# A four-layer graph network on one core: edge programs written out, attribute sums moved to other stages, denominators by one-hot products

## The chip, the cores and the metric

One core of a Trainium2 chip. The metric is the device time of one execution in microseconds (us), of which less is better. All engines' programs are written by hand, with semaphores between them.

## The reference

`x` has 100,000 rows of 128 features; 25,000 edges go from `src` to `dst`. Four layers, each with a residual and a normalisation of rows over the 128 features (`LN`):

```
x = LN(x + relu(segment_sum(norm * sum_b comp[etype,b] * (x[src] @ weight[b]), dst) + bias))      # 8 bases
x = LN(x + segment_sum(edge_weight * x[src], dst) @ W.T + b)
agg = mean of edge_attr (96 wide) over edges grouped by src
h = relu([x, agg] @ W1 + b1) @ W2 + b2;  h = h * sigmoid(h @ Wa + ba)
x = LN(x + relu([x, h] @ W3 + b3) @ W4 + b4)
att = sigmoid(relu(relu((x[src] - x[dst]) @ V1 + c1) @ V2 + c2));  den = segment_sum(att, src)
x = LN(x + segment_sum(att / den[src] * x[src], dst))
```

## The kernel before

Edges are worked in G = 50 turns of 4 tiles (J = 4) of up to 128 edges. Most tiles and signals have two slots, so a turn waits for the turn two before it. Each engine runs its own program, mostly a hardware loop over pairs of turns, with step functions that each engine defines under the same names. A sum over equal indices is made within a turn first: a matrix of equal indices, times the rows (`totals`); all but one of the equal edges are sent to dummy rows, and GpSimd then adds the rows into a table in DRAM by indirect DMAs (`add`, L655), one per tile. Turns of additions to one table follow each other only when the earlier have landed.

- Stage 0 (`edges_0`): GpSimd gathers x[src] (L651), SyncE saves it to `xsrc`. TensorE spreads the indices (`spread`, L1510), VectorE compares them for `dst` (L948) and ScalarE for `src`, VectorE masks them (L967), TensorE counts earlier equal ones, and VectorE makes the unique rows `uniq` (L956 to L960). ScalarE's queue fills the table `agg0`, 1 MB per turn.
- Stage 1 (`edges_1`): messages of the first layer. TensorE multiplies by 8 bases (`product`), VectorE and ScalarE weight each with its coefficient, VectorE reduces 8 to 1 (`message`, L1006), `totals` sums them, ScalarE copies (L1356) and GpSimd adds to `agg0`. SyncE fills `agg1` and `attr`.
- Stage 2 (`edges_2`): GpSimd gathers `agg0` rows, adds the edge attributes to `attr`, and adds the second layer's messages to `agg1`. VectorE's part starts at L1062 and ScalarE ends it at L1386.
- Node stage: 196 tiles of 512 rows, the third layer. It is not touched.
- Stage 3 (`attention`): GpSimd gathers x[src] and x[dst]; the attention's sums `den` are collected in PSUM by products with one-hot columns (L1188, L1192, L1703).
- Stage 4: `den` is written to DRAM, GpSimd gathers it per edge (L808), two turns at a time; messages are summed and added to the table `x3`.
- Final stage: normalisation of all rows, written out without a loop.

Before each indirect group the GpSimd program copies the indices from their table to a small slot (`index`, L645), since a loop has no fixed columns.

## Time and profile before

| | us |
|---|---|
| median of 3 runs | 6236.21 |
| lowest, highest | 6232.47, 6308.33 |
| profiled execution | 6227.07 |
| its span | 6225.3 |
| stage 0 (to the last unique rows) | 0 to 335 |
| stage 1, first addition to the last's landing | 389 to 1073.5 |
| stage 2 | 1073.5 to 2204 |
| node stage | 2204 to 4588 |
| stage 3 | 4588 to 5150 |
| stage 4, from its first addition | 5192 to 5872.6 |
| final stage | 5872.6 to 6225.3 |

The profiled execution is 1.8 us longer than its span and 9 us under the median. Stages follow each other on GpSimd and on SyncE's queue, so the time is the sum of the stages; within a stage the engine or the chain with the longest turn sets its length.

### The profile page before, as it was taken

To read this page: it belongs to the slowest core of one execution; us is meant where nothing else is said; L and a number is where in the kernel's file an instruction comes from. 1 tells how busy PE (TensorE), PEld (TensorE's weight loads), DVE (VectorE), ACT (ScalarE), POOL (GpSimd) and SP (SyncE) were. 2 spreads that over 40 slices of the span, in tenths; PEclk is the share of its full clock that TensorE was granted. 3 is DMA by queue.
4 is the path that set the end of the run, shared out by engine and by line. 5 is a ranking of instruction groups with operands and counts; after the bars stand their busy time and mean duration, and the time that the engine had idled before them with its cause. 6 is when DMAs were issued, how large, how long until landed. Compare 5 with 4: busy or idle time off the path is not lost.

```text
span 6225.3 us, 97726 instructions
## 1 busy us (share of the span) xinstructions
PE 4425.1 (71%) x22541; PEld 3225.0 (52%) x22541; DVE 4202.0 (67%) x11448; ACT 2682.9 (43%) x5457; POOL 4146.4 (67%) x8224
## 2 busy tenths in 40 slices
PE   3468887655555569999999999999978784433200
PEld 3457776555555546666666666666644443333200
DVE  5868887433333369999999999999943432222377
ACT  5857776333333235555555555555521110000166
POOL 5644444777777767777777777777777776777644
PEclk6589999777777789999999999999988987666655
DMA  6755554333333333333333333333312222332388
GB/s 199 273 198 167 174 175 100 56 53 53 51 52 53 45 97 105 104 104 104 104 104 104 104 105 105 106 105 106 102 51 71 71 70 37 39 40 36 91 306 290
DMA packets 393109, 671.21 MB, mean 108 GB/s; under 512 B 108710, under 2 KB 216209, under 8 KB 367953
## 3 DMA queue, kind: packets, MB, share of 16 engines
q1 hardware_dynamic: 238736, 517.13, 24.4%
q0 software_dynamic: 147200, 101.90, 12.6%
q10 hardware_dynamic: 7104, 51.47, 2.1%
q8 instruction: 19, 0.31, 0.0%
q14 instruction: 50, 0.40, 0.0%
HBM read 349.47 MB, written 320.82 MB: 108 GB/s over the span
## 4 chain that ended last, share of the span: by engine, by line
POOL 23%; DVE 21%; issue 12%; PE 3%; DMA 2%; POOLq 1%; ACT 1%; DVEq 1%; SPq 0%; ACTq 0%
DVE vb L1121 6%; POOL x L655 5%; DVE stq L1078 4%; DVE big L1111 4%; POOL fb L651 3%; POOL fa L651 3%; POOL den_e L808 2%; DMA row<-x 2%; POOL py L751 2%; DVE x2s L1135 2%; ACT big L1476 1%; PE yB L1482 1%; DVE big L1157 1%; POOL pc L744 1%; DVE t L1093 1%
## 5 line engine op out<-in xcount | busy, mean ns | idle before, releaser
L655 POOL DMA_INDIRECT agg<-fd,ui x400 | 620.3, 1551 | 392.8 <-ACT fd L1356 240.6
L1482 PE MATMUL bk<-fc,big 128*128 128x128 f32 x3200 | 440.4, 303 | 503.1 <-DVE fc L1220 395.1
L1482 PE MATMUL yB<-big,w 128*128 128x512 f32 x1568 | 736.2, 592 | 0.0
L1482 PEld LDWEIGHTS bk<-fc,big 128*128 128x128 f32 x3200 | 422.2, 217 | 535.6 <-issue 466.4
L1062 DVE SCALAR_TENSOR_TENSOR fe<-fb,fa 128x512 f32<-128x512 f32 x50 | 34.6, 692 | 636.3 <-DMA fb<-agg,gi 622.8
L1425 ACT CAST xh<-bk 128x512 fp32r<-128x512 f32 x196 | 114.9, 586 | 781.9 <-PE bk L1515 781.9
L1515 PE MATMUL bk<-ident,fc 128*128 128x128 f32 x400 | 88.5, 361 | 507.0 <-DVE fc L1070 437.1
L1121 DVE SCALAR_TENSOR_TENSOR vb<-va,nry,fc 128x128 f32<-128x128 f32 x784 | 420.2, 594 | 15.3 <-issue 15.0
L1482 PE MATMUL yA<-agT,w1a 96*128 96x512 f32 x784 | 420.1, 617 | 0.7 <-issue 0.7
L1482 PEld LDWEIGHTS yB<-big,w 128*128 128x128 f32 x1568 | 295.6, 189 | 222.5 <-issue 188.2
L1482 PEld LDWEIGHTS bk<-w4s,prod 128*128 128x128 f32 x3136 | 380.2, 192 | 21.9 <-ACT prod L1439 5.2
L1482 PE MATMUL bk<-w4s,prod 128*128 128x128 f32 x3136 | 381.8, 275 | 3.6 <-ACT prod L1439 3.6
L655 POOL DMA_INDIRECT x<-fd,ui x200 | 316.0, 1580 | 95.4 <-issue 46.8
L1006 DVE TENSOR_REDUCE fc<-prod 128x128 f32<-128x1024 f32 x200 | 378.9, 1935 | 0.5 <-ACT prod L1342 0.5
L655 POOL DMA_INDIRECT attr<-ag,ui x200 | 315.0, 1575 | 93.0 <-POOL ui L645 47.2
L1407 ACT ACTIVATE big<-yA,b1c 128x512 f32<-128x512 f32 x392 | 248.4, 685 | 279.2 <-PE yA L1482 279.2
L1703 PE MATMUL yA<-big,sl 128*128 128x512 f32 (+1 forms) x800 | 318.5, 557 | 28.2 <-DVE sl L1192 28.2
L771 POOL TENSOR_TENSOR fd<-x2s,b4b 128x512 f32<-128x512 f32 x196 | 335.3, 1711 | 0.9 <-DVE t L1093 0.9
L928 DVE TENSOR_SCALAR big<-bk,m 128x512 f32<-128x512 f32 x400 | 272.0, 741 | 86.9 <-PE bk L1510 80.6
L1313 ACT ACTIVATE big<-absd 128x512 f32<-128x512 f32 (+1 forms) x600 | 328.9, 623 | 3.2
L1515 PEld LDWEIGHTS bk<-ident,fc 128*128 128x128 f32 x400 | 58.4, 183 | 519.3 <-DVE fc L1070 446.3
L1418 ACT ACTIVATE fe<-t,nbias,nry 128x128 f32<-128x128 f32 x784 | 320.2, 479 | 10.7 <-POOL nbias L756 10.7
(246 smaller groups left out, 13129.8 us busy)
## 6 DMA issues: line engine op xcount, KB each, us to landing
agg<-row ACTq DMA_DIRECT2D x49, 1024.0 KB
agg<-row SPq DMA_DIRECT2D x49, 1024.0 KB
fa<-in_x_dram SPq DMA_DIRECT2D x196, 256.0 KB, 2.6
fb<-agg SPq DMA_DIRECT2D x196, 256.0 KB, 2.9
fc<-agg SPq DMA_DIRECT2D x196, 256.0 KB, 3.6
x<-fe SPq DMA_DIRECT2D x196, 256.0 KB, 2.1
out_dram<-big SPq DMA_DIRECT2D x49, 1024.0 KB, 4.8
attr<-zeros SPq DMA_DIRECT2D x49, 776.0 KB
```

Source lines behind the costliest of these rows:

```text
L651: nc.gpsimd.indirect_dma_start(tiles[j], None, tab, bass.IndirectOffsetOnAxis(idx[:, j:j + 1], 0)).then_inc(done, 16)
L655: nc.gpsimd.indirect_dma_start(tab, bass.IndirectOffsetOnAxis(idx[j], 0), tiles[j], None, compute_op=ALU.add).then_inc(done, 16)
L771: nc.gpsimd.tensor_tensor(fd[:, tr.s, :, :], x2s[:, tr.s, :, :], b4b[:, :, :], ALU.add).then_inc(qn["x2b"][tr.s], 1)
L928: last = nc.vector.tensor_scalar(out4[:, k, :], bank, m[:, tr.s, k, field:field + 1], None, ALU.is_equal)
L1006: nc.vector.tensor_reduce(fc[:, tr.s, j, :], prod[:, j % 2, :, :].rearrange("p b f -> p f b"), AX.X, ALU.add).then_inc(q1["msg"][tr.s], 1)
L1078: last = nc.vector.bn_stats(place[:, j, :], v[:, j, :])
L1111: last = nc.vector.tensor_tensor(rr[:, tr.s, 2 + k, :], rr[:, tr.s, k, :], att_b[:, tr.s, :], ALU.mult)
L1121: last = nc.vector.scalar_tensor_tensor(vb[:, tr.s, j, :], va[:, tr.s, j, :], nry[:, before.s, 0, j:j + 1], fc[:, tr.s, j, :], ALU.mult, A ...
L1313: last = nc.scalar.activation(out(k), absd[:, k, :], ACT.Relu, bias=1.0, scale=-1.0)
L1418: last = nc.scalar.activation(fe[:, tr.s, j, :], t3[:, tr.s, j, :], ACT.Identity, bias=nbias[:, before.s, j:j + 1], scale=nry[:, before.s, ...
L1482: return nc.tensor.matmul(o, l, r, start=(k == 0), stop=(k == n - 1))
L1703: last = nc.tensor.matmul(yA[:, a:b], l, r[:, a:b], start=start, stop=stop)
```

## The change

1. The GpSimd programs of all edge stages are written out, so that the indirect DMAs read their indices straight from the tables; the index copies go. So are the programs of stage 1 on all engines.
2. The attribute sums leave stage 2. Their unique rows hold only within a pair of tiles, and a turn's two pairs are added one after the other. 25 turns of them (`early_turns`) stand between stages 0 and 1, 25 (`late_turn`) in stage 1, half a turn each. ScalarE's queue fills `attr` and a quarter of `agg0` in stage 0, the rest of `agg0` beside the early turns.
3. Indices are no longer spread by TensorE after stage 0: they are turned once at the start, saved in a table `ends`, and read back by SyncE across all partitions.
4. In stage 0 ScalarE no longer compares. VectorE makes the masked matrix in one operation, and only the columns beyond it; for `src` within a pair only.
5. The 8 weighted products of a message are summed by three halving additions for each message instead of one reduction.
6. `den` stays on the chip, split into a high and a low part. TensorE multiplies a one-hot matrix of `src` by both (`den_rows`), VectorE picks the wanted column (786 wide) with an accumulating operation. In stage 4 ScalarE makes the matrix of equal `dst`, as in stage 1.

Cut to its core, with eight leading blanks taken off each line:

```
+        tr.again(sp, q1["type_hot"])
+        ends_of(tr, type_b, ENDS_TYPE, q1["types_in"])
+        if tr.t % 2 == 0:
+            attr_loads(late_turn(tr.t))
+        tr.again(sp, q1["dst_eq"])
+        ends_of(tr, dst_b, ENDS_DST, q1["ends_in"])
         if part == "turn":
-            fill_turn(sp, attr, zeros, AW, tr.t, s_filla)
             fill_turn(sp, agg1, row1_flat, D, tr.t, s_fill1)
         elif part == "rest":
-            fill_rest(sp, attr, zeros, AW, s_filla)
...
+    def sources_0(st):
+        tr = st.tile(0)
+        tr.again(pool, q0["x_out"], 16)
+        tr.again(pool, q0["x_in"], 64)
+        gate(pool)
+        gather(x, src_x, tr, rows4(fa, tr.s), q0["x_in"][tr.s])
...
+    def add_attr(tr, pair):
+        if pair == 0:
+            tr.now(pool, q1["attr_kept"])
+            tr.before(pool, q1["attr_added"], 64)
+        else:
+            tr.part(pool, q1["attr_added"], 64, 32)
+        gate(pool)
+        add(attr, tr, 0, rows4(ag, tr.s), q1["attr_added"][tr.s], (2 * pair, 2 * pair + 1))
+    for tr in early_turns():
+        add_attr(tr, 0)
+        add_attr(tr, 1)
...
+    def layer0_pool(st):
+        tr = st.tile(0)
+        tr.now(pool, q1["sum_kept"])
+        tr.before(pool, q1["added"], 64)
+        gate(pool)
+        add(agg0, tr, 1, rows4(fd, tr.s), q1["added"][tr.s])
+        add_attr(late_turn(tr.t), tr.t % 2)
+    written_out(layer0_pool, G, 0)
...
-        tr = st.tile(1)
-        if tr:
-            tr.before(pool, q2["attr_added"], 64)
-            gate(pool)
-            index(tr, q2, "gidx2", ui[:, tr.s, :, 0:1], uniq[:, bass.ds(tr.t * J, J), 0:1])
-            tr.now(pool, q2["attr_kept"])
-            gate(pool)
-            add(attr, [ui[:, tr.s, j, 0:1] for j in range(J)], rows4(ag, tr.s), q2["attr_added"][tr.s])
+            gather(agg0, src_x, tr, rows4(fb, tr.s), q2["agg_in"][tr.s])
...
-            add(agg1, [ui[:, tr.s, j, 1:2] for j in range(J)], rows4(fd, tr.s), q2["added"][tr.s])
-    pipeline(pool, layer1_pool, G, 2, 0)
+            add(agg1, tr, 1, rows4(fd, tr.s), q2["added"][tr.s])
+    written_out(layer1_pool, G, 2)
...
-            tr.now(dve, q0["dst_eq"])
-            tr.now(dve, q0["src_eq"])
-            for v in (1, 0):
-                for j in range(J):
-                    last = nc.vector.tensor_tensor(low0(v, tr.s, j), eq0(v, tr.s, j)[:, j * P:(j + 1) * P], lowerb[:], ALU.mult)
+            tr.again(dve, q0["earlier"])
+            for v, key, bank, field, reach in ((1, "dst_bc", yA, DST, J), (0, "src_bc", yB, SRC, 2)):
+                tr.now(dve, q0[key])
+                other = slot_bank(bank, tr.s)
+                for k in range(J):
+                    last = nc.vector.scalar_tensor_tensor(low0(v, tr.s, k), other[:, k * P:(k + 1) * P], m[:, tr.s, k, field:field + 1],
+                                                          lowerb[:], ALU.is_equal, ALU.mult)
+                    beyond = slice((k + 1) * P, (k // reach + 1) * reach * P)
+                    if beyond.start < beyond.stop:
+                        last = nc.vector.tensor_scalar(eq0(v, tr.s, k)[:, beyond], other[:, beyond], m[:, tr.s, k, field:field + 1],
+                                                       None, ALU.is_equal)
...
+    def source_equal(tr):
+        tr.now(dve, q1["src_in"], 16)
+        tr.again(dve, q1["attr_sum"])
+        for k in range(J):
+            pair = slice(k // 2 * PAIR, (k // 2 + 1) * PAIR)
+            last = nc.vector.tensor_scalar(src_eq1[:, tr.s, k, :], src_b[:, tr.s, pair], meta[:, tr.t * J + k, SRC:SRC + 1], None, ALU.is_equal)
...
+    def messages(tr, pair):
+        first = pair * J
+        for a in range(2):
+            j = 2 * pair + a
+            tr.part(dve, q1["y_read"], J, j + 1)
+            tr.part(dve, q1["y_read_scalar"], J, j + 1)
+            nc.vector.tensor_tensor(prod[:, a, 0:4, :], prod[:, a, 0:4, :], prod[:, a, 4:8, :], ALU.add).then_inc(q1["folded"][tr.s], 1)
+        for a in range(2):
+            tr.part(dve, q1["folded"], 2 * J, first + a + 1)
+            nc.vector.tensor_tensor(prod[:, a, 0:2, :], prod[:, a, 0:2, :], prod[:, a, 2:4, :], ALU.add).then_inc(q1["folded"][tr.s], 1)
+        for a in range(2):
+            tr.part(dve, q1["folded"], 2 * J, first + a + 3)
+            nc.vector.tensor_tensor(fc[:, tr.s, 2 * pair + a, :], prod[:, a, 0, :], prod[:, a, 1, :], ALU.add).then_inc(q1["msg"][tr.s], 1)
+    for tr in early_turns():
+        source_equal(tr)
...
+            if tr.t % 2 == 0:
+                source_equal(late_turn(tr.t))
+            messages(tr, 0)
...
+        tr, nxt = st.tile(0), st.tile(1)
+        if tr:
+            stp = Steps(dve, c4s, tr, 1)
+            tr.again(dve, q4["msg"])
+            for j in range(J):
+                tr.part(dve, q4["den_ps"], J, j + 1)
+                tr.before_part(dve, q4["den_picked"], J, j + 1)
+                nc.vector.scalar_tensor_tensor(picked[j], numbers[:], m[:, tr.s, j, SRC_Q:SRC_Q + 1], yAB[j % 2][:, 0:DQ],
+                                               ALU.is_equal, ALU.mult, accum_out=den_e[:, tr.s, j:j + 1]).then_inc(q4["den_picked"][tr.s], 1)
+            tr.now(dve, q4["den_picked"], J)
+            stp.step(nc.vector.reciprocal(att_n[:, tr.s, :], den_e[:, tr.s, :]))
+            stp.close()
+            nc.vector.tensor_tensor(att_n[:, tr.s, :], att_n[:, tr.s, :], att_all[:, bass.ds(tr.t * J, J)], ALU.mult).then_inc(q4["weight"][tr.s], 1)
+            tr.now(dve, q4["weight"])
+            tr.now(dve, q4["h_in"], 16)
+            nc.vector.tensor_tensor(fc[:, tr.s, :, :], fa[:, tr.s, :, :],
+                                    att_n[:, tr.s, :].rearrange("p (j o) -> p j o", o=1).to_broadcast([P, J, D]),
+                                    ALU.mult).then_inc(q4["msg"][tr.s], 1)
+        after = st.tile(2)
+        if after:
+            after.again(dve, q4["den_picked"], J)
+            after.again(dve, q4["dst_eq"])
+            meta_slot(after, q4)
+        if nxt:
+            nxt.now(dve, q4["src_in"], 16)
+            nxt.again(dve, q4["den_ps"], J)
+            nc.vector.tensor_scalar(xh[:, nxt.s, :], src_b[:, nxt.s, :], part[:], None, ALU.is_equal).then_inc(q4["src_hot"][nxt.s], 1)
+    pipeline(dve, weight_messages, G, 2, 0)
...
+    def fill_agg0(t):
+        if t == FILL_TURNS:
+            fill_rest(act, agg0, row0_flat, D, s_fill0)
+        elif t < FILL_TURNS:
+            fill_turn(act, agg0, row0_flat, D, t, s_fill0)
     act.wait_ge(s_row, 16 * 16)
-    edge_steps(act, edges_0)
+    for t in range(G):
+        if t:
+            Turn((t - 1) // 2, (t - 1) % 2).now(act, q0["x_in"], 64)
+        if t == FILL_TURNS:
+            fill_rest(act, attr, zeros, AW, s_filla)
+        else:
+            fill_turn(act, attr, zeros, AW, t, s_filla)
+        if t % 4 == 3:
+            fill_agg0(t // 4)
+    def keep_attr(tr):
+        tr.now(act, q1["attr_sum"])
+        tr.again(act, q1["attr_added"], 64)
+        nc.scalar.copy(flat(ag, tr.s), bk[3][:, 0:J * AW]).then_inc(q1["attr_kept"][tr.s], 1)
+    for n, tr in enumerate(early_turns()):
+        fill_agg0(FILL_WITH + 2 * n)
+        fill_agg0(FILL_WITH + 2 * n + 1)
+        keep_attr(tr)
...
+        tr.now(pe, q1["src_eq"])
+        tr.now(pe, q1["attr_in"], 16)
+        tr.before(pe, q1["attr_kept"])
+        for j in range(J):
+            for n in range(2):
+                k = j // 2 * 2 + n
+                last = mm(bk[3][:, j * AW:(j + 1) * AW], src_eq1[:, tr.s, k, j % 2 * P:(j % 2 + 1) * P], at[:, tr.s, k, :], n, 2)
+        last.then_inc(q1["attr_sum"][tr.s], 1)
...
+        for a, b in ((0, T), (T, DQ)):
+            for k, den_part in enumerate((den_high, den_low)):
+                last = mm(yAB[j % 2][:, a:b], xh[:, tr.s, j * P:(j + 1) * P], den_part[:, a:b], k, 2)
+        last.then_inc(q4["den_ps"][tr.s], 1)
     def edges_4(st):
-        nxt, tr = st.tile(1), st.tile(0)
-        if nxt:
-            nxt.now(pe, q4["meta"])
-            nxt.before(pe, q4["dst_eq"])
-            spread(nxt, bk[1], DST, q4["dst_bc"][nxt.s])
-        if tr:
-            tr.now(pe, q4["dst_eq"])
-            tr.now(pe, q4["msg"])
-            tr.before(pe, q4["sum_kept"])
-            totals(big0[:, tr.s, :, :], lambda k: fc[:, tr.s, k, :], lambda j: cols(bk[2], j), q4["sum"][tr.s])
+        tr, prev = st.tile(0), st.tile(-1)
+        if tr:
+            tr.now(pe, q4["src_hot"])
+            for j in range(J):
+                den_rows(tr, j)
+        if prev:
+            prev.now(pe, q4["dst_eq"])
+            prev.now(pe, q4["msg"])
+            prev.before(pe, q4["sum_kept"])
+            totals(big0[:, prev.s, :, :], lambda k: fc[:, prev.s, k, :], lambda j: cols(bk[2], j), q4["sum"][prev.s])
```

In the last block `mm` is a matmul; the GpSimd program of stage 3 is likewise `written_out`, with its gathers unchanged in number; stage 4's keeps its four additions per turn, each turn waiting for those of the turn before.

## Rows read from the trace of the kernel before

**Rows 1.** Work by stage: length, busy us of each engine (instructions), granted clock, DMA share, GB/s.
```profile
60.00:335.00 275.00, 122.18 (x1393) 114.61 (x1391) 223.91 (x797) 230.52 (x400) 176.35 (x219) 0.51 0.74 271
390.00:1070.00 680.00, 586.65 (x3685) 490.05 (x3684) 559.64 (x584) 485.34 (x1258) 316.52 (x248) 0.99 0.55 160
1070.00:2200.00 1130.00, 624.71 (x4192) 595.54 (x4192) 423.46 (x1645) 339.02 (x600) 852.63 (x751) 0.73 0.38 51
4588.00:5150.00 562.00, 439.17 (x1460) 251.00 (x1460) 218.10 (x539) 86.32 (x198) 404.75 (x498) 0.88 0.25 70
5190.00:5872.00 682.00, 262.35 (x1764) 250.59 (x1763) 175.57 (x334) 29.30 (x50) 513.60 (x460) 0.69 0.29 37
```
**Rows 2.** Timeline of one turn of stage 0: start, duration (us), engine, line, operation.
```profile
202.61 0.23 DVE L932 TENSOR_SCALAR m<-meta 128x28 f32 x1
202.87 2.73 DVE L948 TENSOR_SCALAR big<-yA,m 128x512 bf16<-128x512 f32 x4
205.63 0.17 DVE L956 TENSOR_TENSOR dd<-dummy_row,meta 128x8 f32<-128x8 f32 x1
```
**Rows 3.** Timeline of VectorE: lengths of operations by their columns.
```profile
336.36 1.23 DVE L982 TENSOR_TENSOR wcl<-wcat,wch 128x1024 fp32r<-128x1024 f32 x1
5149.16 1.11 DVE L1192 TENSOR_SCALAR sl<-numbers,m,sm 128x128 f32<-128x128 f32 x4
```
**Rows 4.** Timeline of GpSimd, stage 2: its additions and gathers; idle time before each in brackets.
```profile
1604.60 1.58 POOL L655 DMA_INDIRECT agg<-fd,ui  x1 [0.90 <-POOL ui L645]
1606.48 1.54 POOL L655 DMA_INDIRECT agg<-fd,ui  x1 [0.30 <-issue]
1615.42 0.95 POOL L651 DMA_INDIRECT fb<-agg,gi  x1 [0.30 <-issue]
```
**Rows 5.** Timeline of GpSimd: additions that wait for additions, stage 4's end, then stage 1.
```profile
5859.08 1.57 POOL L655 DMA_INDIRECT x<-fd,ui  x1 [0.31 <-issue]
5862.51 0.19 POOL L645 COPY ui<-uniq 128x4 int32<-128x4 int32 x1 [1.86 <-DMA x<-fd,ui]
5863.59 1.58 POOL L655 DMA_INDIRECT x<-fd,ui  x1 [0.90 <-POOL ui L645]
839.29 0.19 POOL L645 COPY ui<-uniq 128x4 int32 x1 [2.09 <-DMA agg<-fd,ui]
```
**Rows 6.** Timeline of one turn of stage 1, TensorE and VectorE.
```profile
838.67 3.81 PE L1482 MATMUL bk<-fc,big 128*128 128x128 f32 x32 [1.78 <-DVE fc L1006]
842.75 0.60 PE L1510 MATMUL bk<-ident,m 128*128 128x128 f32 x4
848.49 3.78 DVE L1006 TENSOR_REDUCE fc<-prod 128x128 f32<-128x1024 f32 x2
852.33 3.84 PE L1482 MATMUL bk<-fc,big 128*128 128x128 f32 x32 [1.52 <-DVE fc L1006]
```
**Rows 7.** Timeline of stage 2: the chain that starts with a gather's landing.
```profile
1619.48 0.69 DVE L1062 SCALAR_TENSOR_TENSOR fe<-fb,fa 128x512 f32<-128x512 f32 x1 [13.32 <-DMA fb<-agg,gi]
...
1629.55 4.87 PE L1482 MATMUL yB<-at,big 128*128 128x97 f32 x32
...
1639.76 0.59 ACT L1386 COPY fd<-yA 128x512 f32<-128x512 f32 x1 [0.19 <-ACT big L1313]
```
**Rows 8.** Timeline of stage 3: VectorE beside GpSimd's gathers, and the next turn's first gather.
```profile
4801.06 2.36 DVE L1188 TENSOR_SCALAR big<-numbers,m 128x786 f32<-128x786 f32 x4
4801.25 1.26 POOL L651 DMA_INDIRECT fa<-x,gi  x1 [0.30 <-issue]
4811.17 0.97 POOL L651 DMA_INDIRECT fa<-x,gi  x1 [0.81 <-POOL gi L789]
```
**Rows 9.** Timeline of stage 4: the same sums of messages at a high and a low clock.
```profile
5795.75 3.84 PE L1482 MATMUL bk<-fc,big 128*128 128x128 f32 x32 [0.32 <-ACT fd L1468]
5817.36 6.77 PE L1482 MATMUL bk<-fc,big 128*128 128x128 f32 x32 [17.33 <-DVE fc L1220]
```
**Rows 10.** DMA queues of the page: one that brings instructions (packets, MB, share).
```profile
q14 instruction: 50, 0.40, 0.0%
```

More of the change, by code:

```diff
@@ L155, in pair_steps, with written_out, early_turns, late_turn @@
     pipeline(eng, step, PAIRS, ahead, 0)
+def written_out(step, count, ahead, behind=0):
+    for n in range(-ahead, count + behind):
+        step(Step(count, n))
+def early_turns():
+    return [Turn(t // 2, t % 2) for t in range(EARLY)]
+def late_turn(t):
+    t = EARLY + t // 2
+    return Turn(t // 2, t % 2)
 class Steps:
@@ L443, in gnn_kernel @@
                    {"low": "hot", "earlier": "small_ps", "rows": "rows",
[L444 to L447 removed]
+                    **same("meta dst_bc src_bc"), "x_in": "gathered", "x_out": "rows_saved"})
@@ L641, in _, with column, unique, gather @@
             pool.wait_ge(s_e, 16 * 7)
-            def index(tr, q, key, slot, source):
-                nc.gpsimd.tensor_copy(slot, source).then_inc(q[key][tr.s], 1)
-                tr.now(pool, q[key])
-                gate(pool)
-            def gather(tab, idx, tiles, done):
+            def column(tile, t, j):
+                return tile[:, t * J + j:t * J + j + 1]
+            def unique(t, j, v):
+                return uniq[:, t * J + j, v:v + 1]
+            def gather(tab, idx, tr, tiles, done):
@@ L672, in _ @@
-            q0["rows"].all(pool)
-            pool.wait_ge(s_fill0, 16 * (FILL_TURNS + 1))
-            with pool.Fori(0, G // 2) as i:
-                for s in range(2):
-                    tr = Turn(i, s)
-                    tr.before(pool, q1["added"], 64)
-                    gate(pool)
-                    index(tr, q1, "uidx", ui[:, s, :, 1:2], uniq[:, bass.ds(tr.t * J, J), 1:2])
-                    tr.now(pool, q1["sum_kept"])
-                    gate(pool)
-                    add(agg0, [ui[:, s, j, 1:2] for j in range(J)], rows4(fd, s), q1["added"][s])
+            def sources_0(st):
[4 more added lines that the diff above has]
+                gather(x, src_x, tr, rows4(fa, tr.s), q0["x_in"][tr.s])
```

369 lines of the change are left out of this document (154 added, 215 removed).

## The prediction

> **What bounds the kernel now.** I read the work by stage first. In stage 2, 1130 us long, GpSimd is busy for 853 us and no other engine for more than 625; in stage 4 it is busy for 514 of 682 [rows 1]. Its timeline there shows indirect DMAs back to back: starts of additions 1.88 us apart (1.85 further into a group), a gather every 0.95 + 0.30 = 1.25, and an idle time of 0.90 behind an index copy where it is 0.30 otherwise [rows 4]. A turn of stage 2 has 12 of them and takes 1130/50 = 22.6 us. Stage 1 is another case: TensorE is busy for 587 of 680 us, VectorE for 560 [rows 1], and GpSimd waits for them. Its turn, from one start of the sums to the next, is 852.33 - 838.67 = 13.66 us: a loop of sums on TensorE, the spread of types, a product, coefficients, the spread of `dst`, the last product, the last weighting and two reductions on VectorE [rows 6]. Stage 0 is a chain between three engines: VectorE's turn of 275/50 = 5.5 us with 224 us of work in 275, and a granted clock near the lower level, 1.2 GHz (0.51) [rows 1]. I take what each stage's next limit will be.
>
> **Stage 0: longer.** VectorE's comparison of `dst` (2.73 us) used to run while TensorE spread the next turn's indices and counted; from the copy of the metadata at 202.61 to the unique rows' first step at 205.63 are 3.02 us, and the comparison covers them [rows 2]. In the new order the step is: metadata, wait for that count, three small steps (0.7 us, like those before the masking), then all comparing and masking. That last part is 8 operations of 128 columns and 5 of 128 to 384. A 128-column operation on float data takes 1.11/4 = 0.28 us [rows 3], a 512-column one 2.73/4 = 0.68 [rows 2]; so 8 x 0.26 + 0.53 + 0.40 + 3 x 0.26 = 3.8 us. The turn is 3.0 + 0.7 + 3.8 = 7.5, less 0.1 for fewer counting products: 7.4 (bounds: 6.4 if small operations take 0.18, 8.0 at 0.28 each and slower reads). ScalarE's removed comparison was in the shadow of this and gives nothing. 50 x (7.4 - 5.5) = **+95 us**. The gathers, 50 x 4 x 1.25 = 250 us, stay hidden.
>
> **Early attribute turns: new, on the path.** GpSimd takes a pair (two additions), waits for its landing, then the next pair. Nothing else runs but fills: ScalarE keeps turn t only when turn t-2 has landed, and starts stage 1 after the last of them, about two turns before their end. The price of a pair: one start to the next 1.86, then from the last start to the landing 5862.51 - 5859.08 = 3.43 in a quiet stage, and 1.54 for the last addition and 2.09 of waiting under fills, 3.63 [rows 5]; then to the next start. With an index copy that was 5863.59 - 5862.51 = 1.08 [rows 5]; without it I take 0.7 (bounds 0.3 and 1.08). With 3.65 a pair is 6.2, a turn 12.4 us; the fills, 2 MB per turn, last for 19 turns, and the other 6 take 12.0. That makes 308 us (bounds 280, and 375 if landings under this load take 5). The first needs the split weights (5.5 us of VectorE, as now) and its own short chain, 5 us; ahead of stage 1's first addition stand another 3 us. Stage 1's first addition thus comes at 335 + 95 + 5.5 + 5 + 308 + 3 = 751.5 in place of 389: **+362 us** (the 95 are in it).
>
> **Stage 1: shorter turn.** The two spreads leave the loop, 0.36 and 0.40 us as they advance (the types' runs over its successor) [rows 6]. Two reductions took 3.78 [rows 6]; halving costs, from a 1024-wide addition at 1.23 us [rows 3] and so about 0.61, 0.36 and 0.24 for 512, 256 and 128, 1.2 per message. 2.6 for two with the waits between them would save 1.2, but ScalarE's last products now end only 0.5 before VectorE's last steps can, so I take 0.9. Odd turns: 13.66 - 0.8 - 0.9 = 12.0. Even turns add 8 float32 attribute products, half of the 32 records that take 3.81 [rows 6], 1.9 us, in a place where TensorE will be idle for about 0.6 to 0.9, and 1.1 us of source comparison: 13.0. Mean 12.5 (bounds 11.6, 13.7). GpSimd has 4 + 2 additions, 11.2, with its gates 12: just under. 50 x 12.5 + 3 = 628 against 684.5: **-57 us**.
>
> **Stage 2: the gain.** Per turn 4 gathers and 4 additions stay: 4 x 1.25 + 4 x 1.85 = 12.4 us. Two gates without index copies lie between 0 and 0.8 each (the idle 0.90 in place of 0.30, and the copy [rows 4]); I take 0.35. That is 13.2 (bounds 12.5, 14.5). The wait for the turn before's additions is covered by the gathers (3.43 after the last start, against 1.85 + 5.0). What comes next is latency: a gather starts two turns before its addition, and its landing to the kept sum took 1639.76 + 0.59 - 1619.48 = 20.9 us, of which 4.9 were attribute sums that go, besides the spreads [rows 7]: 15 to 16. From the landing, 7 us after a turn's start, to the addition, 5 us into the second turn after it, there are 2 x 13.2 + 5 - 7 = 24 us. 50 x 13.2 + 15 for filling = 675 against 1130.5: **-455 us**.
>
> **Stage 3.** A turn is 8 gathers and an index step, 11.2 us on average. The step goes (0.81 idle in place of 0.30, and two copies [rows 8]), a gate stays: 10.55. **-33 us**. TensorE, busy for 439/50 = 8.8 us of a turn [rows 1], stays beneath.
>
> **Stage 4.** The denominators' gathers go: now nothing covers the wait between turns of additions. A turn is 3 x 1.87 + 3.43 + 0.7 = 9.75 us [rows 5] in place of 680.6/50 = 13.6. Against it stands TensorE: four `den_rows` of 786 columns twice, 4 x 2 x 786 columns at one per cycle are 2.6 us at 2.4 GHz and 5.2 at 1.2; the sums take 3.84 or 6.77 [rows 9]: 6.4 to 12 us. VectorE picks four times 786 columns; the nearest row, 1024 columns in 1.23 [rows 3], gives about 1.0 each, and with a message, a one-hot matrix and small steps 7. The loop of both is 8.3 us at the high clock, near 12 at the low one. With TensorE busy for most of a turn I expect a clock between, and 9.8 (bounds 9.1, 12.1). 50 x 9.8 = 490 against 680.6: -190; `den` no longer goes through DRAM, but the first turn's longer chain takes most of that back: -3. **-193 us.** Node and final stages: 0.
>
> **Sum.** 362 - 57 - 455 - 33 - 193 = -376; 6227 - 376 = 5851 for the profiled execution, 5860 with the 9 us by which the median lies above it.
>
> **Rivals.**
> (a) TensorE decides stage 4 at the low clock. For it: 0.69 there and two lengths, 3.84 and 6.77, of the same work [rows 1, 9]. Against it: more work per us than now. 50 x (12 - 9.8) = +110: 5970. Chance 0.17.
> (b) VectorE's quick operations hold up GpSimd. Equal matrices are now made from SBUF, in stage 2 by VectorE, 4 x 0.4 us per turn; four such operations (2.36 us) lengthened one gather from 0.95 to 1.26, no more [rows 8], and 0.1 is in my terms. If each held GpSimd for its full length, it would be 1.6 us in stage 2, 0.6 on average in stage 1, 0.4 in stage 4: 130 us, 5990. Chance 0.08. The Trainium skill (SBUF — State Buffer, section on SBUF's two separate sides) states that rule: VectorE in a two-port mode shuts out the descriptor writing of GpSimd's DMAs altogether, 620 ns becoming about 3100. By that the sum would be this rival's; the trace's 0.31 does not agree.
> (c) The early turns cost less: landings of two additions come sooner, or stage 0's turn is 6.4. 25 x 2 x 1 + 50 = -100: 5760. Chance 0.13.
> (d) Slower. Written-out programs are not held but fetched. On the path GpSimd has 25 + 50 + 50 + 50 + 50 = 225 such turns. Each us of stall per turn costs 225 us; from 1.7 us per turn the gain is gone, and at 2.5 the time is 6420. Against it: the final stage is written out too and its turns agree, and the queue that brings instructions carried 50 packets, 0.4 MB, in the whole run [rows 10]. Chance 0.03; a quarter of it (half a us per turn, 5970) is likelier and stands in the range. The Trainium skill (Advanced Engine Details and Errata, ISA Cache) gives an engine other than TensorE two lines of 256 instructions each, so that loops would fit and these programs would not; no row here prices a miss, and by it alone rival (d) would be the sum.
>
> **How the numbers follow.** My forecast 0.59, (a) 0.17, (b) 0.08, (c) 0.13, (d) 0.03. The bounds of the stages, each added to 5860, reach from about -50 (stage 0), -30, -45, -35 and -35 below to +30, +65, +60, +65 and +115 above; they won't all fall on one side. The range 5740 to 6080 takes in (a), (b) and (c). 2% of 6236 is 125 us, about what can be told from no change: 6111 is reached only by (a) and (b) together with bad bounds. Faster 0.91, same 0.06, slower 0.03.
>
> **What the profile of the changed kernel would show.** Stage 0's last unique rows near 430; attribute additions in pairs with 3.5 us from the second start to the landing, a turn near 12.4; `agg0`'s first addition near 750; starts of turns 12.5 apart in stage 1, 13.2 in stage 2, 10.5 in stage 3, and 9.8 in stage 4 with `den_rows` beneath. I would be wrong by most if GpSimd waits for ScalarE's kept sums in stages 2 or 4 instead of for its own DMAs, or if gaps without a releaser stand in the written-out programs.

## The result, and the profile after

The changed kernel took 5983.43 us (median of 4 runs, 5978.55 to 6023.56) against 6234.58; the ratio is 0.958, 95% interval 0.951 to 0.965. So it is faster by 251 us; the forecast was 5860, a gain of 376.

The profiled execution is the slowest of the four, 6023.56 us (span 6021.8); the others lie between 5979 and 5985. Its node stage, which the change doesn't touch, is 57 us longer than in the kernel before (2446 us from start to start; 2389 to 2395 in nine of the kernels below), and is explained at the end. Stages 1 and 2 come to 15 to 27 us less in it than in five kernels below that leave both stages as they are, which fits the 40 us, and not 57, by which the whole is above the others.

Work by stage in the kernel after (columns as in [rows 1]): stage 0, early attribute turns, stages 1 and 2, node stage, stages 3 and 4.

```profile
60.00:428.00 368.00, 115.05 (x1184) 107.89 (x1184) 220.84 (x838) 0.00 (x0) 175.44 (x186) 0.50 0.59 213
428.00:790.00 362.00, 116.36 (x514) 107.55 (x515) 49.90 (x165) 27.69 (x66) 155.72 (x100) 0.52 0.60 162
790.00:1470.00 680.00, 589.74 (x3688) 494.06 (x3686) 439.38 (x1068) 494.02 (x1286) 500.64 (x300) 0.99 0.66 156
1470.00:2132.00 662.00, 424.74 (x2200) 387.52 (x2200) 360.82 (x1645) 87.67 (x150) 523.16 (x406) 0.70 0.42 77
2132.00:4573.00 2441.00, 2341.74 (x9804) 1477.41 (x9804) 2304.72 (x6077) 1276.93 (x2353) 1572.48 (x5246) 0.99 0.30 100
4573.00:5080.00 507.00, 415.68 (x1442) 239.07 (x1443) 217.43 (x530) 84.83 (x194) 384.32 (x400) 0.91 0.25 78
5080.00:5668.00 588.00, 413.17 (x2464) 348.81 (x2462) 297.45 (x670) 264.67 (x457) 315.24 (x201) 0.92 0.44 89
```

The same in groups of GpSimd's indirect DMAs (shortest, median and longest in ns, then the first and the last start). These starts are the borders of the stages.

```profile
L701 POOL DMA_INDIRECT fa<-in_x_dram,src_x x200: 938/944/1235, 13.6 to 350.7; - x100
L701 POOL DMA_INDIRECT fb<-agg,src_x x200: 940/947/1712, 1470.9 to 2101.9; - x100
L701 POOL DMA_INDIRECT fa<-x,src_x x200: 951/955/1482, 4574.1 to 5074.4; - x100
L705 POOL DMA_INDIRECT agg<-fd,uniq x400: 1552/1562/2057, 790.9 to 2128.2; - x134
L705 POOL DMA_INDIRECT attr<-ag,uniq x200: 1552/1553/2501, 440.4 to 1469.0; - x100
L705 POOL DMA_INDIRECT x<-fd,uniq x200: 1557/1559/1948, 5121.6 to 5664.5; - x100
```

The same starts in the trace of before: first `agg` addition 389.0, first gather of stage 2 1074.6, last `agg` addition 2199.4, gathers of stage 3 4588.7 to 5143.7 (after: 4574.1 to 5079.4), last `x` addition 5869.2, span 6225.3. The differences make a ledger; the predicted column is the prediction's.

| stretch | before | after | difference | predicted |
|---|---|---|---|---|
| to the first `agg` addition | 389.0 | 790.9 | +401.9 | +362 |
| stage 1 | 685.6 | 680.0 | -5.6 | -57 |
| stage 2 | 1124.8 | 657.3 | -467.5 | -455 |
| node stage | 2389.3 | 2445.9 | +56.6 | 0 |
| stage 3 | 555.0 | 505.3 | -49.7 | -33 |
| stage 4, from stage 3's last gather | 725.5 | 585.1 | -140.4 | -193 |
| final stage | 356.1 | 357.3 | +1.2 | 0 |
| sum | 6225.3 | 6021.8 | -203.5 | -376 |

Without the node stage the sum is -260, near the -251 of the medians. Three terms fell short, by 40, 51 and 53 us.

**Stage 0** came as worked out: from one copy of the metadata to the next 415.29 - 407.96 = 7.33 us here, 7.5 in most turns. Where the comparison covered TensorE's count [rows 2], VectorE now waits 2.65 us. VectorE in the kernel after:

```profile
407.96 0.18 DVE L959 TENSOR_SCALAR m<-meta 128x28 f32 x1 [0.17 <-DVE sl L987]
410.78 0.17 DVE L975 TENSOR_TENSOR dd<-dummy_row,meta 128x8 f32<-128x8 f32 x1 [2.65 <-PE bk L1538]
415.29 0.18 DVE L959 TENSOR_SCALAR m<-meta 128x28 f32<-128x28 f32 x1
```

**Early attribute turns.** GpSimd in the kernel after; a turn is 573.63 - 559.81 = 13.8 us, and the two pairs of a turn wait differently, 2.4 and 4.6 us. The first turn takes 20.9 us; near the end, with the fills over, turns take 11.7 to 11.9 (one 17.4).

```profile
559.81 1.55 POOL L705 DMA_INDIRECT attr<-ag,uniq  x1 [2.41 <-issue]
561.66 1.55 POOL L705 DMA_INDIRECT attr<-ag,uniq  x1 [0.30 <-issue]
567.84 1.55 POOL L705 DMA_INDIRECT attr<-ag,uniq  x1 [4.62 <-DMA attr<-ag,uniq]
...
573.63 1.55 POOL L705 DMA_INDIRECT attr<-ag,uniq  x1 [2.38 <-issue]
```

**Stage 1.** Starts of TensorE's sums (L1577 by the helper's line L1538) in the kernel after. The even turn, 1003.72 to 1019.70, takes 16.0 us where [rows 6] had 13.66: its attribute products waited 2.29 us for VectorE's source comparison, and the sums stand behind them. Odd turns take 11.2 to 11.7, 4.6 less than most even ones.

```profile
1003.72 3.84 PE L1538 MATMUL bk<-fc,big 128*128 128x128 f32 x32
...
1017.83 2.03 PE L1538 MATMUL bk<-at,big 128*128 128x97 f32 x16 [2.29 <-DVE big L1033]
1019.70 3.76 PE L1538 MATMUL bk<-fc,big 128*128 128x128 f32 x32
```

**Stage 2.** GpSimd after, against [rows 4]: neither gate adds anything to the 0.30 of a plain step, though the second marks a wait for a landing. A turn (1711.00 - 1698.08) is 12.9.

```profile
1698.08 1.30 POOL L701 DMA_INDIRECT fb<-agg,src_x  x1 [0.30 <-issue]
1699.69 0.97 POOL L701 DMA_INDIRECT fb<-agg,src_x  x1 [0.30 <-DMA agg<-fd,uniq]
...
1711.00 1.18 POOL L701 DMA_INDIRECT fb<-agg,src_x  x1 [0.30 <-issue]
```

**Stage 4.** GpSimd after. In the middle of the stage the next turn starts 5.2 us behind the last addition, where [rows 5] gave 3.43 + 0.7; the turn is 10.97 on average (542.9/49.5). In the last four turns, when nothing is loaded any more, it starts 4.05 to 4.15 behind, and a turn is 9.67 to 9.76.

```profile
5403.81 1.56 POOL L705 DMA_INDIRECT x<-fd,uniq  x1 [0.30 <-issue]
5409.02 1.56 POOL L705 DMA_INDIRECT x<-fd,uniq  x1 [3.65 <-DMA x<-fd,uniq]
...
5629.78 1.58 POOL L705 DMA_INDIRECT x<-fd,uniq  x1 [2.50 <-DMA x<-fd,uniq]
...
5639.45 1.56 POOL L705 DMA_INDIRECT x<-fd,uniq  x1 [2.50 <-DMA x<-fd,uniq]
```

And SyncE's queue in the same stretch, three loads of 256 KB each, issued while the last addition is about to start:

```profile
5402.49 0.32 SPq L550 DMA_DIRECT2D va<-ends  x1
5402.85 0.43 SPq L651 DMA_DIRECT2D fa<-hsrc  x1
5403.76 0.32 SPq L550 DMA_DIRECT2D vb<-ends  x1
```

### The profile page after: what moved, and what is told of

It reads as the page before. It is cut to its first block, busy times and chain, and to the rows that moved or that the text cites. A ratio compares the mean times of both kernels' runs of the same rounds, so it can differ in the third digit from the quotient of the medians.

```text
span 6021.8 us, 92929 instructions
## 1 busy us (share of the span) xinstructions
PE 4429.3 (74%) x21349; PEld 3173.1 (53%) x21349; DVE 4165.1 (69%) x12399; ACT 2452.7 (41%) x5057; POOL 3804.2 (63%) x7599
## 4 chain that ended last, share of the span: by engine, by line
POOL 19%; DVE 17%; PE 9%; issue 8%; DMA 8%; ACT 2%; POOLq 1%; DVEq 1%; SPq 0%; ACTq 0%
PE yB L1538 7%; DVE big L1155 6%; POOL x L705 4%; DMA x<-fd,uniq 4%; DVE stq L1122 3%; DVE vb L1165 3%; POOL fb L701 2%; POOL fa L701 2%; DMA fb<-x,dst_x 2%; DMA row<-x 2%; POOL py L805 1%; ACT big L1532 1%; POOL py L804 1%; POOL py L803 1%; DVE t L1137 1%
## 5 line engine op out<-in xcount | busy, mean ns | idle before, releaser
L705 POOL DMA_INDIRECT agg<-fd,uniq x400 | 643.4, 1608 | 230.3 <-issue 136.0
L1538 PE MATMUL yB<-big,w 128*128 128x512 f32 x1568 | 736.2, 592 | 0.0
L705 POOL DMA_INDIRECT attr<-ag,uniq x200 | 330.6, 1653 | 307.6 <-issue 202.2
L705 POOL DMA_INDIRECT x<-fd,uniq x200 | 314.9, 1574 | 270.8 <-DMA x<-fd,uniq 169.8
L1538 PE MATMUL bk<-fc,big 128*128 128x128 f32 x3200 | 388.5, 281 | 49.6 <-ACT fd L1515 44.3
L1538 PE MATMUL yA<-agT,w1a 96*128 96x512 f32 x784 | 418.9, 615 | 0.7 <-issue 0.7
L1538 PEld LDWEIGHTS yB<-big,w 128*128 128x128 f32 x1568 | 295.7, 189 | 222.5 <-issue 188.2
L1538 PEld LDWEIGHTS bk<-fc,big 128*128 128x128 f32 x3200 | 373.5, 195 | 68.8 <-issue 53.1
L1155 DVE TENSOR_TENSOR big<-big,att_b 128x512 f32<-128x512 f32 x392 | 408.2, 1082 | 0.3 <-ACT att_b L1480 0.3
L1538 PEld LDWEIGHTS bk<-w4s,prod 128*128 128x128 f32 x3136 | 381.3, 192 | 22.7 <-ACT prod L1486 5.3
L788 POOL TENSOR_TENSOR pa<-stq 128x12 f32<-128x12 f32 x202 | 48.9, 242 | 534.5 <-DVE stq L1122 534.5
L1538 PE MATMUL bk<-w4s,prod 128*128 128x128 f32 x3136 | 383.0, 275 | 3.6 <-ACT prod L1486 3.6
L1538 PE MATMUL bk<-at,big 128*128 128x97 f32 x800 | 144.8, 354 | 292.5 <-ACT ag L1380 221.3
L1538 PE MATMUL yA<-ff,big 128*128 128x128 f32 x1600 | 290.5, 366 | 36.1 <-issue 36.1
L1538 PE MATMUL yA<-xh,w1h 128*128 128x512 f32 x392 | 313.9, 801 | 0.0
L1538 PEld LDWEIGHTS yA<-ff,big 128*128 128x128 f32 x1600 | 282.4, 278 | 48.8 <-issue 48.8
```

The lines of the kernel that those rows point to most:

```text
L705: nc.gpsimd.indirect_dma_start(tab, bass.IndirectOffsetOnAxis(unique(tr.t, j, v), 0), tiles[j], None, compute_op=ALU.add).then_inc(done, 16)
L1155: last = nc.vector.tensor_tensor(rr[:, tr.s, 2 + k, :], rr[:, tr.s, k, :], att_b[:, tr.s, :], ALU.mult)
L1538: return nc.tensor.matmul(o, l, r, start=(k == 0), stop=(k == n - 1))
```

## Experiments

The questions: which parts of the change pay, where the three missing terms went, and whether they can be had back. Theory: the written-out programs are nearly the whole gain; early turns, an exposed wait in stage 0 and one in stage 1 give back what the rest brings. Ratios are against the kernel before, timed on the same chip. Differences in us are against the changed kernel's 5983.43, which was timed apart from them; the kernel before, timed beside each group, had medians from 6225.64 to 6234.58, so such a difference is uncertain by several us.

**1. The written-out programs alone.** The kernel before, with this in each edge stage of GpSimd and the same in its other loops:

```diff
-  index(tr, q2, "gidx", gi[:, tr.s, :], src_x[:, bass.ds(tr.t * J, J)])
-  gather(agg0, gi[:, tr.s, :], rows4(fb, tr.s), q2["agg_in"][tr.s])
+  gather(agg0, src_x, tr, rows4(fb, tr.s), q2["agg_in"][tr.s])
-  pipeline(pool, layer1_pool, G, 2, 0)
+  written_out(layer1_pool, G, 2)
```

> The kernel before with one part of the change alone: GpSimd's edge programs are written out and the index copies are gone; attribute additions stay in stage 2, reductions and denominator gathers stay. Theory: without index copies a turn of stage 2 falls from 22.6 us to about 19.9 (12 indirect DMAs and three gates of 0.3), stage 3 from 11.2 to 10.2, stage 4 from 13.6 to about 12.5: -135, -50 and -55 us, together about -240, so 5995 us, the same as the whole change. Then all other parts of the change together pay nothing: what stage 2 and stage 4 gain by them goes back in stage 0, the early turns and a long stage 1. Rival 1: most of the gain is the move of the attribute additions and the one-hot denominators; then this kernel gains only some 80 us, 6150. Rival 2: written-out programs cost something at fetch: not faster at all.

Measured 5999.40 us, ratio 0.963 (0.961 to 0.964): 233 us faster, nearly all of the change's 251. Its stage 2:

```profile
1058.00:2067.00 1009.00, 629.56 (x4192) 600.34 (x4192) 420.39 (x1645) 338.03 (x599) 823.77 (x599) 0.76 0.40 57
```

Stage 2 falls from 1130 to 1009 with all 12 indirect DMAs in it: 20.2 us a turn. So moving the attribute additions bought some 350 us in stage 2, and the early turns alone took 350.5 ahead of stage 1. From stage 3's last gather to the last addition it took 673.9 us, so with the one-hot denominators' 585.1 these are worth 89.

**2. Stage 0's order undone.**

```diff
 def edges_0(st):
     ...
+    tr = st.tile(0)      # compare and mask (unchanged body)
     tr = st.tile(-1)     # unique rows (unchanged body)
-    tr = st.tile(0)      # compare and mask
```

> The changed kernel with one order undone: in stage 0 VectorE compares and masks turn n before it makes the unique rows of turn n-1, so the comparison covers TensorE's count again, as it did before. Theory (stage 0 is longer because that cover is gone): its turn falls from 7.33 us to about 5, the last unique rows come near 345 us instead of 428, limited from then on by the gathers (end near 350), and the run ends 70 to 80 us sooner, near 5905. Rival: the fills and gathers, not the chain between VectorE and TensorE, set the pace (the fills move 3 times the bytes per us they moved then): turn 6.5 or more, gain under 45 us.

Measured 5923.91 us, ratio 0.950 (0.948 to 0.952): 60 us under the changed kernel. The first `agg` addition comes at 717.2 instead of 790.9, so the stage gave back 74, but stage 1, which the edit leaves alone, took 701 us in place of 680:

```profile
717.00:1418.00 701.00, 609.58 (x3683) 514.24 (x3682) 439.64 (x1068) 494.04 (x1284) 505.78 (x300) 0.96 0.65 152
```

The granted clock is 0.96 where the kernel after has 0.99. The clock was at its lower level for 51 us of this stage, for 10 in the kernel after. The other kernels with the same stage 1 fall in line: 688 us with 30, 690 with 31, 698 with 50, 701 with 55. So nearly half a us of stage 1 is lost for each us at the lower level. Why one kernel has more of it than another was not tried. The stage 0 turn now is 4.7 to 5 us; the gathers end at 350.7 and set the end.

**3. The source comparison a turn ahead.**

```diff
     weighted(tr, 0)
     weighted(tr, 1)
-    if tr.t % 2 == 0:
-        source_equal(late_turn(tr.t))
     messages(tr, 0)
     ...
     nxt.now(dve, q1["coef"])
+    if nxt.t % 2 == 0:
+        source_equal(late_turn(nxt.t))
```

> The changed kernel with one step of stage 1 moved: VectorE makes the source comparison for a half attribute turn in the turn before, behind the coefficients, instead of between the second weighting and the first messages. Theory (even turns of stage 1 are long because TensorE's attribute products wait 2.3 us for that comparison and push its sums back): even turns fall from 16.0 to about 13.5 us, odd ones grow by under 0.5 us, gain 25 x 2 to 2.5 = 50 to 65 us, near 5925. Rival: GpSimd's six additions of an even turn decide it; then the idle time only moves and the gain is under 15 us.

Measured 5914.28 us, ratio 0.949 (0.947 to 0.951): 69 us better, a little more than expected (the stage itself gives 64). TensorE in this kernel, without a wait ahead of the attribute products:

```profile
1006.67 3.84 PE L1538 MATMUL bk<-fc,big 128*128 128x128 f32 x32
1018.32 1.92 PE L1538 MATMUL bk<-at,big 128*128 128x97 f32 x16
1020.07 3.76 PE L1538 MATMUL bk<-fc,big 128*128 128x128 f32 x32
```

Even turns take 13.4, odd ones 11.3; the stage is 616 us, where I had predicted 628.

**4. Halving undone.** `messages` makes two reductions over 8 parts again, as [rows 6] shows them.

> The changed kernel with one part undone: the messages of stage 1 are summed by one reduction over 8 parts each, as before, not by three halving additions. Theory (stage 1 is set by the loop of VectorE and TensorE; a pair of reductions took 3.78 us, a pair of halving sums takes 2.35 to 2.5): a turn gets 0.9 to 1.4 us longer, 45 to 70 us in all, near 6040. Rival: GpSimd or ScalarE's products set the pace and the reductions fit beside them: under 15 us.

Measured 6097.66 us, ratio 0.978 (0.972 to 0.983): 114 us slower than the changed kernel, well over the expectation. A pair of its reductions, and its stage 1:

```profile
1207.46 3.79 DVE L1041 TENSOR_REDUCE fc<-prod 128x128 f32<-128x1024 f32 x2
...
797.00:1593.00 796.00, 642.00 (x3687) 546.47 (x3685) 574.76 (x682) 504.05 (x1285) 468.41 (x300) 0.92 0.57 133
```

against two halving sums of the kernel after, which take 1003.67 - 1001.31 = 2.36 us:

```profile
1001.31 1.28 DVE L1043 TENSOR_TENSOR prod<-prod 128x512 f32<-128x512 f32 x2
1002.51 0.76 DVE L1046 TENSOR_TENSOR prod<-prod 128x256 f32<-128x256 f32 x2
1003.18 0.49 DVE L1049 TENSOR_TENSOR fc<-prod 128x128 f32<-128x128 f32 x2
```

A pair gains 1.43 (3.79 - 2.36), and a turn 2.3 (15.9 against 13.6). But that isn't the price of the reductions alone. The granted clock is 0.92 here, 0.99 in the kernel after, with 119 us of the stage at the lower level in place of 10. By the nearly half a us for each (experiment 2), an estimate gives the clock 50 of the stage's 116 us and the reductions some 65, 1.3 us per turn: about what one pair gains, and inside the expectation. The turns agree in part: even ones, all at the high level, take 18.5 us for 15.9; 24 of the odd ones, each with a stretch at the lower level, take 13.3 for 11.3, and the only one without takes 11.5. Whether the longer waits caused the lower clock was not tried. As it ran, without halving, stage 1 was 110 us longer than in the kernel before (796 against 686).

**5. The fills of `agg0` away from the early turns.**

```diff
-    if t % 4 == 3:
-        fill_agg0(t // 4)
+    fill_agg0(t)
 for n, tr in enumerate(early_turns()):
-    fill_agg0(FILL_WITH + 2 * n)
-    fill_agg0(FILL_WITH + 2 * n + 1)
     keep_attr(tr)
```

> The changed kernel with all fills of agg0 in stage 0, one with each turn, and none beside the early attribute turns. Theory (every second pair of early additions waits 4.6 us instead of 2.4 for its landing because 1 MB fills burst through the same queues): an early turn falls from 13.85 us to about 12.1 over its first 19 turns, 35 to 40 us, and stage 0, where the chain of TensorE and VectorE sets 7.33 us, has room for 38 MB more: near 5945. Rival: stage 0 then moves about 130 MB in 368 us and its gathers and fills set the pace; what the early turns gain goes back there: no change.

Measured 5956.90 us, ratio 0.955 (0.949 to 0.960): 27 us better. The first attribute addition stays at 440.3, the early turns shrink from 350.5 to 314.8; stage 1, at a granted clock of 0.96, took 698 us. GpSimd in it, a turn of 11.9 us with 2.45 and 2.62 of waiting:

```profile
561.27 1.55 POOL L705 DMA_INDIRECT attr<-ag,uniq  x1 [2.52 <-issue]
...
567.30 1.55 POOL L705 DMA_INDIRECT attr<-ag,uniq  x1 [2.62 <-DMA attr<-ag,uniq]
...
573.16 1.55 POOL L705 DMA_INDIRECT attr<-ag,uniq  x1 [2.45 <-issue]
```

**6. No early turns.** On every engine, `late_turn` in stage 1 becomes `half_of(1, t)` and stage 2 gets the other halves; `early_turns` goes, and the fills are those of experiment 5.

```diff
-    t = EARLY + t // 2
+    t = (0 if stage == 1 else EARLY) + t // 2
 ...
     add(agg1, tr, 1, rows4(fd, tr.s), q2["added"][tr.s])
+    add_attr(half_of(2, tr.t), tr.t % 2)
```

> The changed kernel with the attribute additions spread over other stages: no early turns, attribute turns 0 to 24 in halves beside stage 1 and turns 25 to 49 in halves beside stage 2; both tables are filled in stage 0. Theory (25 early turns of 13.85 us are a wait for landings with nothing beside it; the same additions in stage 2 cost only their issue, 2 x 1.86 + 0.3 = 4.0 us for a half turn): -350 for the early turns, +200 in stage 2 (a turn of 12.9 becomes 16.9 us), -150 together, near 5830. Rival: the fills in stage 0 now burst past what it can take, +60 us, near 5890. Second rival: additions to attr and agg1 wait for each other in stage 2 too, a turn of over 18.5 us; then the gain is under 70 us.

Measured 5882.57 us, ratio 0.941 (0.935 to 0.948): 101 us better in the median. The profiled run fell in the longer form of the node stage (2469 us), as one other of the four may have (5915.3; the two fastest took 5849.6 and 5849.8). By starts: first `agg` addition 469.2 (-321.7), stage 2's DMAs 850 us (+193). A turn of stage 2 is 1513.19 - 1496.83 = 16.4 us, with no gap over 0.31 in it: two more additions cost their issue there and nothing else.

**7. Stage 4 with less to load.** `dst_b[0:16]` in the load of `dst` ends and `fa[0:16]` in that of `hsrc`: 16 of 128 partitions, 32 KB each in place of 256. The kernel leaves out the rest of these rows, so comparisons and messages of stage 4 use stale ones.

> The changed kernel with two loads of stage 4 cut to 16 of 128 partitions each (dst ends and hsrc), so that SyncE's 768 KB per turn become 304 KB; the comparisons with dst and the messages of that stage then use stale rows for the other partitions: that work is left incomplete. Theory (the landing of the last addition takes 5.2 us instead of 4.1 because SyncE's loads are issued just before it and share its queues): the landing falls to about 4.1 and the turn of stage 4 from 10.97 to 9.9, gain about 50 us. Rival: the chain between TensorE, VectorE and ScalarE sets the pace of stage 4, and GpSimd's wait would be there anyway: gain under 15 us.

Measured 5961.54 us, ratio 0.957 (0.955 to 0.958): 22 us better, between the two theories. The turn is 10.4; from the last addition's start to the next start are 4.9 us in the median, 5.5 in the kernel after. The load of `src` ends is whole, and the order of issue is the same, which fits the delay that is left.

**8. The same loads, whole, but later.**

```diff
+  if tr.t >= 6:
+      Turn(tr.i - 3, s).now(sp, q4["added"], 64)
   ends_of(tr, src_b, ENDS_SRC_P, q4["src_in"])
+  if tr.t >= 5:
+      Turn((tr.t - 5) // 2, 1 - s).now(sp, q4["added"], 64)
   ends_of(tr, dst_b, ENDS_DST, q4["ends_in"])
```

> The changed kernel with the three loads of each turn of stage 4 held back: SyncE issues them only when an addition's landing has been seen (that of five or six turns before), so they no longer start beside the last addition of a turn, whose landing GpSimd waits for. No work is left out. Theory (the landing takes 1.2 us more because these 768 KB are in the queues with it; at the end of the stage, when loads are over, the idle time is 2.50 us and the turn 9.67): the turn falls from 10.97 to 9.7 to 9.9 us, gain 50 to 60 us, near 5930. Rival: the loads then meet other additions, or come late for ScalarE's distances; the turn stays over 10.6 and the gain is under 20 us.

Measured 5939.21 us, ratio 0.952 (0.949 to 0.956): 44 us better. GpSimd in it, from the last addition of a turn on:

```profile
5392.69 1.56 POOL L709 DMA_INDIRECT x<-fd,uniq  x1 [0.30 <-issue]
5396.80 1.57 POOL L709 DMA_INDIRECT x<-fd,uniq  x1 [2.55 <-DMA x<-fd,uniq]
```

The additions of the stage now span 490.7 us (5099.1 to 5589.8) in place of 542.9, 9.9 a turn on average, near the predicted 9.8; most landings are seen 4.0 to 4.2 us behind the last start, the longest 5.4. The same work with the loads issued later takes away nearly all of the excess, so that excess in stage 4 was the meeting of loads with a landing that is waited for.

**9. The node stage's addition moved.** GpSimd's `fd<-x2s,b4b` stands in the middle of `batch`, ahead of its three rounds of refinement, not behind it.

> The changed kernel with one instruction of the node stage moved: GpSimd's addition of 512 columns (x2s + b4b) stands in the middle of its batch of small steps, not behind it, so that it falls beside VectorE's work on PSUM. Theory (in the profiled execution of the changed kernel this addition of 1.7 us falls on VectorE's scaling, which takes 2.35 us for 1.28, and TensorE waits 0.37 us for it in each of 196 turns; in other executions it falls on another operation, off the path): VectorE's operations with two SBUF inputs keep their short times, 1.28 and 1.13, its busy time in the stage falls by some 150 us, and the stage's turn falls from 12.45 or 12.18 to 11.95 us, TensorE's own busy time: a stage of 2345 us, and a run of 5940 to 5955. Rival: the addition lengthens whatever VectorE does beside it; then its busy time stays near 2300 and the run within 10 us of 5983.

Measured 6632.54 us, ratio 1.064 (1.060 to 1.068): 649 us slower. Both theories fell. VectorE in it:

```profile
2999.65 1.28 DVE L1161 TENSOR_TENSOR big<-big,att_b 128x512 f32<-128x512 f32 x2
3000.84 1.14 DVE L1171 SCALAR_TENSOR_TENSOR vb<-va,nry,fc 128x128 f32<-128x128 f32 x4
...
3007.36 1.11 DVE L1185 TENSOR_SCALAR x2s<-vb,nmean,nry 128x128 f32<-128x128 f32 x4 [4.47 <-POOL fd L826]
```

The short times came (1.28 and 1.14, VectorE's busy time 2088 in place of 2305 us), but VectorE may write the next `x2s` only when the addition has read the old one, and the addition now stands behind a wait for VectorE's own statistics: VectorE waits 4.47 us for it, and a turn takes 15.2 us in place of 11.9 to 12.3.

**10. Experiments 2, 3 and 6 together.**

> The changed kernel with three edits together: stage 0 compares and masks ahead of the unique rows, stage 1's source comparison is made a turn ahead, and the attribute additions stand in halves beside stages 1 and 2 with both tables filled in stage 0. Theory: the gains of the single edits add up, 60 + 69 + 150, near 5705 (stage 0 to about 356 us, stage 1 near 620, stage 2 near 850). Rival: with a shorter stage 0 the fills (130 MB in 350 us, 370 GB/s) set its end, and the 60 us of the first edit are lost: near 5765.

Measured 5758.99 us, ratio 0.928 (0.922 to 0.934). The rival held: the gathers end at 412.9, waiting for the saved rows that they overwrite, with 317 GB/s moved in the stage. Stages 1 and 2 took 616 and 848 us. Stage 0's window:

```profile
60.00:440.00 380.00, 132.67 (x1262) 122.17 (x1261) 238.01 (x899) 10.53 (x27) 177.64 (x188) 0.51 0.85 317
```

**11. Those with experiments 8 and 9.**

> All edits together: stage 0's order, the source comparison a turn ahead, attribute additions in halves beside stages 1 and 2, the node stage's addition in the middle of the batch, and the loads of stage 4 held back. Theory: the last two add up with the first three (5759): 5759 - 30 - 55, near 5675. Rival: one of the two shows nothing alone and nothing here, 5705 to 5730.

Measured 6337.02 us, ratio 1.016 (1.012 to 1.021): the edit of experiment 9 costs here what it cost alone.

**12. Those with experiment 8, without 9.**

> The changed kernel with the four edits that paid: stage 0's order, the source comparison a turn ahead, attribute additions in halves beside stages 1 and 2 with both tables filled in stage 0, and the loads of stage 4 held back. Theory: the last touches another stage than the first three, so its 44 us come off their 5759: near 5715, the fastest of all. Rival: in those three edits together stage 4 starts from other buffers and the loads come late; then no gain over 5759.

Measured 5704.68 us (5700.63 to 5777.70), ratio 0.919 (0.913 to 0.925): 526 us under the kernel before and 279 under the changed one; the fastest of all.

## Why the prediction was right or wrong

The time lay in the range and the sign was right, but the gain was 251 us for 376. Three terms of the sum were too favourable by 144 us, and stages 2 and 3 gave 29 more than I took. The time itself, 5983, is next to those of rivals (a) and (b), 5970 and 5990; that is chance, as neither of their prices shows in the trace.

- **Stage 0: right** in size and cause (7.5 us for 7.4, end 428.6 for 430). Experiment 2 takes it back with one reordering.
- **Early attribute turns: 13.85 us for 12.4.** The mis-sized term is the landing under fills. I took 3.63 from one wait beside the fills of stage 1, which are 1.8 MB per turn, nearly the 2 MB here. What differs is when they go out. In stage 1 of the kernel before they were issued 5.9 and 5.4 us ahead of the last addition's start; here ScalarE issues both together, 2.5 us ahead of the second addition of the first pair, and that pair's landing is the one that takes long (4.6 us of waiting in place of 2.4). Without fills (experiment 5) a turn is 11.9, and so it is at the end of the early turns in the kernel after, near the 12.0 of my quiet term. The 350.5 us that the early turns took lie between my 308 and the upper bound of 375, which had landings of 5.
- **Stage 1: two errors of opposite sign.** Odd turns were taken at 12.0 and took 11.3: halving, taken at 0.9 per turn, is worth about 1.3 at an equal clock (experiment 4, an estimate; 2.3 with the clock's share). The failed step is the half attribute turn, taken at 1.0 us per even turn "in a place where TensorE will be idle"; an even turn takes 4.6 more than an odd one. The products wait for a comparison that VectorE makes behind two weightings, and push the sums back. I priced the products' length, not what they wait for. With that wait gone (experiment 3) the stage takes 616 us, under my 628.
- **Stage 2: right**, 657 us for 675. My 0.35 for each gate was too much; a gate without a copy costs nothing visible.
- **Stage 3:** 50 for 33, for the same reason: 10.2 us a turn, 8 gathers of 1.25 and one lengthened.
- **Stage 4: 10.97 us for 9.8.** The 3.43 us to the landing came from the end of the run, where nothing else is in flight [rows 5]. In the stage itself SyncE's loads are, issued just ahead of the last addition. Experiment 8 gives 9.9 by moving them alone.
- **Rival (a), TensorE at the low clock: no.** 0.92 in stage 4, the high level of 2.4 GHz for most of it, and the sums take 3.8 us as in the faster row of [rows 9].
- **Rival (b), quick operations block GpSimd: its mechanism shows, its price does not.** In stage 2 of the kernel after, a gather beside VectorE's equality operations (four of 0.48 us, one 0.4 behind the other) takes up to 1.71 us for 0.94:

```profile
1555.69 1.67 DVE L952 TENSOR_SCALAR big<-va,m 128x512 f32<-128x512 f32 x4
1555.79 1.71 POOL L701 DMA_INDIRECT fb<-agg,src_x  x1 [0.30 <-issue]
```

The gather ends at 1557.50, 0.14 behind the last of them. Of the 60 gathers that are clearly lengthened in this stage, 47 end 0.11 to 0.16 us behind the end of one of the four, and 12 that start in the middle of one end 0.83 to 0.84 behind it. So single operations do hold a gather up until they end. The rule of the Trainium skill (SBUF — State Buffer, on the two separate sides), that such an operation holds up descriptor writing for its whole length, agrees with that. The prediction argued against it from one row, 0.31 us beside a group of four taken as one length. What made the rival small is that a gather is held only when it meets an operation, and mostly less long than in the rows above: 16 us over the whole stage, 0.3 per turn, where the rival took 1.6.
- **Rival (c), cheaper early turns: no**, the reverse.
- **Rival (d), stalls of written-out programs: no.** Experiment 1 has them alone and gains 233 us; in its stage 2, 594 of 597 intervals between indirect DMAs are 0.30 or 0.31 us. The queue that brings instructions carried more in the kernel after (93 packets where [rows 10] has 50), so more is fetched, but no gap comes from it. By the sizes in the Trainium skill (Advanced Engine Details and Errata, ISA Cache: "Only 2 cache lines!", of 256 instructions each) such a program doesn't fit; a cost of that does not show here.

The conclusion the prediction did not draw, though its own numbers held it: -455 in stage 2 is some 120 from the index copies and 350 from the moved additions, and +308 is the price of the same additions elsewhere. Experiment 6 shows a cheaper place.

## What to carry to other kernels

A DMA that another DMA must wait for costs its issue plus its landing where nothing stands between, and its issue alone behind other indirect DMAs: fill the gap with other work before making a phase of it. Take a landing's price from a row with the same traffic at the same distance from it: nearly the same bytes, issued 3 us nearer, cost 2 us more. Look at the granted clock of a stage in both kernels before a difference is laid to the edit. Of a step put into a loop, price what it waits for as well as its length; and of a step moved back, ask who may not overwrite its input until it is done.
